# A block solve taken over columns from the last to the first, with seven of eight rounds of transposed inverses made while it runs

## The edit

The solve now goes from column 31 down to column 1, with the system scaled by rows rather than by columns, so that the inverse's columns are final from the last on. TensorE makes the rounds in the order 7 to 0, each as soon as its columns are final, the last one after the projection of the second unit. The first unit's product and taps stand between columns 4 and 3 on VectorE. ScalarE copies 6 rounds and VectorE 2 (5 and 3 before), and ScalarE's rounding of the second unit's weights comes after its second copy. The load of those weights is issued ahead of the last store of gate rows. Two buffers change places in `arena`.

```diff
-        nm, o = view(0, GB, 2, P)
+        pq0, o = view(0, GB, 2, P)
         tst, o = view(o, GB, SB)
-        pq0, o = view(o, GB, 2, P)
+        nm, o = view(o, GB, 2, P)
+        vc, o = view(o, GB, P)
+        vs, o = view(o, GB, P)
         pq1, o = view(o, GB, 2, P)
-        vc, o = view(o, GB, P)
-        vs, o = view(o, GB, P)
...
-        INV_BANKS = (3, 4, 5, 6, 7)
+        INV_BANKS = (4, 5, 6, 7, 3)
-        BY_ACT = 5
+        BY_ACT = 6
+        NEAR = 9
+        LAST = 3
...
-                for i in range(2):
-                    store_zs(NU // 2 - 2 + i, i)
+                store_zs(NU // 2 - 2, 0)
                 sp.wait_ge(z_mm, NU * (g + 1))
                 apart(sp)
                 load_v(1, 1)
+                store_zs(NU // 2 - 1, 1)
...
-        def substitute(eng, g):
-            per_group = 2 * (SB - 1)
-            for j in range(SB - 1):
-                rows = SB - 1 - j
-                shape = [P, NSB, rows, j + 1]
-                prod = early[:, 2560:2560 + NSB * rows * (j + 1)].rearrange("p (b i c) -> p b i c", b=NSB, i=rows)
-                col = sysT[:, j + 1:SB, :, j].rearrange("p i b -> p b i").unsqueeze(3).to_broadcast(shape)
-                row = inv[:, :, j, 0:j + 1].unsqueeze(2).to_broadcast(shape)
-                below = inv[:, :, j + 1:SB, 0:j + 1]
+        def solved(g, k):
+            return g * 2 * (SB - 1) + 2 * (SB - k)
+
+        def substitute(eng, g, columns):
+            for k in columns:
+                rows = SB - k
+                shape = [P, NSB, rows, k]
+                scratch = early[:, 2560:2560 + NSB * rows * k] if k >= NEAR else arena[:, 3200:3200 + NSB * rows * k]
+                prod = scratch.rearrange("p (b i c) -> p b i c", b=NSB, i=rows)
+                col = inv[:, :, k:SB, k].unsqueeze(3).to_broadcast(shape)
+                row = sysT[:, k, :, 0:k].unsqueeze(2).to_broadcast(shape)
+                left = inv[:, :, k:SB, 0:k]
...
                 eng.tensor_tensor(prod, col, row, ALU.mult).then_inc(b_v, 1)
-                eng.tensor_tensor(below, below, prod, ALU.subtract).then_inc(b_v, 1)
+                eng.tensor_tensor(left, left, prod, ALU.subtract).then_inc(b_v, 1)
...
-                pool.wait_ge(b_v, 2 * (SB - 1) * (g + 1))
+                pool.wait_ge(b_v, solved(g, NEAR))
...
-                round_vz(ld_wv, v_proj, v_hi, g * NU + 1, 1, 0, 0)
-                for i in range(2):
-                    act.wait_ge(st_zs[i], 16 * (NU // 4) * (g + 1) + 16)
-                apart(act)
...
-                act.wait_ge(b_v, 2 * (SB - 1) * (g + 1))
+                act.wait_ge(b_v, solved(g, NEAR))
                 vtap0(0, n0)
-                for r in range(BY_ACT):
-                    inverse_out(r)
-                act.wait_ge(b_itr, EVAC * (g + 1))
+                for m in range(2):
+                    inverse_out(m)
+                round_vz(ld_wv, v_proj, v_hi, g * NU + 1, 1, 0, 0)
+                for m in range(2, 4):
+                    inverse_out(m)
+                for i in range(2):
+                    act.wait_ge(st_zs[i], 16 * (NU // 4) * (g + 1) + 16)
                 apart(act)
+                for m in range(4, BY_ACT):
+                    inverse_out(m)
...
-                        betT[:, :, 4 * r:4 * r + 4].rearrange("p a i -> p i a").unsqueeze(3)
-                        .to_broadcast([P, 4, NSB, SB]), ALU.mult).then_inc(b_sys, 1)
+                        betT[:, :, :].unsqueeze(1).to_broadcast([P, 4, NSB, SB]), ALU.mult).then_inc(b_sys, 1)
...
-                substitute(nc.vector, g)
+                substitute(nc.vector, g, range(SB - 1, LAST, -1))
...
-                dve.wait_ge(b_v, 2 * (SB - 1) * (g + 1))
-                apart(dve)
                 n_part(0, 0)
                 for tap in range(1, TAPS):
                     vtap(0, 0, n0, tap)
+                substitute(nc.vector, g, range(LAST, 0, -1))
...
-                pe.wait_ge(b_v, 2 * (SB - 1) * (g + 1))
-                pe.wait_ge(z_act, 2 * NU * (g + 1) + 4)
-                apart(pe)
-                for r in range(EVAC):
-                    if r >= 5:
-                        pe.wait_ge(b_inv, g * BY_ACT + r - 4)
+                def inverse_rows(m):
+                    r = EVAC - 1 - m
+                    pe.wait_ge(b_v, solved(g, 4 * r + 1))
+                    if m == 4:
+                        pe.wait_ge(z_act, 2 * NU * (g + 1) + 4)
+                    if m >= 5:
+                        pe.wait_ge(b_inv, g * BY_ACT + m - 4)
+                    apart(pe)
                     for c in range(4):
-                        ins = nc.tensor.transpose(bank(INV_BANKS[r % 5], 4, P)[:, c, :],
+                        ins = nc.tensor.transpose(bank(INV_BANKS[m % 5], 4, P)[:, c, :],
                                                   inv[:, :, :, 4 * r + c].rearrange("p a i -> p (a i)"), ident[:, :])
                     ins.then_inc(b_itr, 1)
+                for m in range(EVAC - 1):
+                    inverse_rows(m)
                 for k in range(DK):
                     vproj(n0 + 1, k)
+                inverse_rows(EVAC - 1)
```

More of the change, by code:

```diff
@@ L390, in _ @@
             phase_d_sync(nc, sp, DV, x1_dram, ctx_in)
-        def substitute(eng, g):
-            per_group = 2 * (SB - 1)
-            for j in range(SB - 1):
-                rows = SB - 1 - j
-                shape = [P, NSB, rows, j + 1]
-                prod = early[:, 2560:2560 + NSB * rows * (j + 1)].rearrange("p (b i c) -> p b i c", b=NSB, i=rows)
-                col = sysT[:, j + 1:SB, :, j].rearrange("p i b -> p b i").unsqueeze(3).to_broadcast(shape)
-                row = inv[:, :, j, 0:j + 1].unsqueeze(2).to_broadcast(shape)
-                below = inv[:, :, j + 1:SB, 0:j + 1]
-                if j:
-                    eng.wait_ge(b_v, g * per_group + 2 * j)
+        def solved(g, k):
[9 more added lines that the diff above has]
+                left = inv[:, :, k:SB, 0:k]
+                if k < SB - 1:
+                    eng.wait_ge(b_v, solved(g, k + 1))
                 eng.tensor_tensor(prod, col, row, ALU.mult).then_inc(b_v, 1)
-                eng.wait_ge(b_v, g * per_group + 2 * j + 1)
-                eng.tensor_tensor(below, below, prod, ALU.subtract).then_inc(b_v, 1)
+                eng.wait_ge(b_v, solved(g, k) - 1)
+                eng.tensor_tensor(left, left, prod, ALU.subtract).then_inc(b_v, 1)
         @block.gpsimd
@@ L699, in round_out, with inverse_out @@
                     nc.scalar.copy(gh, g32).then_inc(c_round, 1)
-                def inverse_out(r):
-                    act.wait_ge(b_itr, g * EVAC + r + 1)
-                    nc.scalar.copy(diagI[:, 4 * r:4 * r + 4, :], bank(INV_BANKS[r % 5], 4, P)).then_inc(b_inv, 1)
-                act.wait_ge(b_v, 2 * (SB - 1) * (g + 1))
-                vtap0(0, n0)
-                for r in range(BY_ACT):
-                    inverse_out(r)
-                act.wait_ge(b_itr, EVAC * (g + 1))
+                def inverse_out(m):
+                    r = EVAC - 1 - m
+                    act.wait_ge(b_itr, g * EVAC + m + 1)
+                    nc.scalar.copy(diagI[:, 4 * r:4 * r + 4, :], bank(INV_BANKS[m % 5], 4, P)).then_inc(b_inv, 1)
+                act.wait_ge(b_v, solved(g, NEAR))
+                apart(act)
+                vtap0(0, n0)
+                for m in range(2):
[5 more added lines that the diff above has]
+                    act.wait_ge(st_zs[i], 16 * (NU // 4) * (g + 1) + 16)
                 apart(act)
+                for m in range(4, BY_ACT):
+                    inverse_out(m)
                 vsilu(n0)
@@ L994, in group @@
                 apart(dve)
-                for r in range(BY_ACT, EVAC):
-                    dve.wait_ge(b_itr, g * EVAC + r + 1)
-                    nc.vector.tensor_copy(diagI[:, 4 * r:4 * r + 4, :], bank(INV_BANKS[r % 5], 4, P)).then_inc(b_late, 1)
+                for m in range(BY_ACT, EVAC):
+                    r = EVAC - 1 - m
+                    dve.wait_ge(b_itr, g * EVAC + m + 1)
+                    nc.vector.tensor_copy(diagI[:, 4 * r:4 * r + 4, :], bank(INV_BANKS[m % 5], 4, P)).then_inc(b_late, 1)
                 dve.wait_ge(b_inv, BY_ACT * (g + 1))
```

## The computation

```python
state = state * exp(g_t)
kv_pred = einsum('bhk,bhkv->bhv', k_t, state)
delta = b_t * (v_t - kv_pred)
state = state + einsum('bhk,bhv->bhkv', k_t, delta)
out_t = einsum('bhk,bhkv->bhv', q_t, state)
```

## Where the time went without the edit

| | us |
|---|---|
| time before, median of 3 (2456.71 to 2463.17) | 2461.53 |
| the profiled execution's own time | 2465.08 |
| its span | 2463.3 |
| PE busy | 2190.4 (89%) |
| DVE busy | 1940.9 (79%) |
| ACT busy | 1445.5 (59%) |
| POOL busy | 1085.4 (44%) |

### Profiler output for the unedited kernel

The page is one execution under the profiler, slowest core; times in us unless marked ns, Lnnn a source line. Parts: engine busy times, 40 slices in busy tenths (PEclk is TensorE's granted clock), DMA queues, the critical chain, the costliest instruction groups (busy, mean ns, idle before and its releaser), DMA issues. The chain is left out here.

```text
span 2463.3 us, 53414 instructions
## 1 busy us (share of the span) xinstructions
PE 2190.4 (89%) x15692; PEld 1572.9 (64%) x15709; DVE 1940.9 (79%) x2879; ACT 1445.5 (59%) x3044; POOL 1085.4 (44%) x1200
## 2 busy tenths in 40 slices
PE   5889999978988999978899999889899999578886
PEld 2654777754645777745647777646457777467774
DVE  4889788856988888747897888569878888689996
ACT  3867555535966555537775555459655555236665
POOL 0440555530622555513504555406215555366761
PEclk9989999979999999979999999789989999889998
DMA  1115121111133111211061112111341211300000
GB/s 30 47 37 195 47 60 60 60 44 45 41 114 118 60 60 60 64 40 39 28 202 50 61 62 62 44 43 43 100 131 51 60 60 58 121 22 29 25 14 16
DMA packets 170286, 154.05 MB, mean 63 GB/s; under 512 B 13648, under 2 KB 145296, under 8 KB 170192
## 3 DMA queue, kind: packets, MB, share of 16 engines
q1 hardware_dynamic: 167888, 150.78, 19.6%
q10 hardware_dynamic: 2304, 2.10, 0.2%
HBM read 115.08 MB, written 37.75 MB: 62 GB/s over the span
## 5 line engine op out<-in xcount | busy, mean ns | idle before, releaser
L454 POOL TENSOR_TENSOR diag<-gam,kkm x208 | 162.5, 781 | 327.4 <-ACT arena L614 249.9
L949 DVE SCALAR_TENSOR_TENSOR arena<-ps,convwb,arena 128x508 f32<-128x508 f32 (+2 forms) x384 | 283.8, 739 | 28.3 <-ACT arena L671 7.5
L504 POOL TENSOR_TENSOR gl<-arena,gh 128x512 fp32r<-128x512 f32 x128 | 163.4, 1276 | 278.2 <-ACT gh L699 278.2
L699 ACT CAST gh<-arena 128x512 fp32r<-128x512 f32 x128 | 79.2, 619 | 337.5 <-DVE arena L985 337.5
L833 DVE SCALAR_TENSOR_TENSOR arena<-ps,convwb,arena 128x508 f32<-128x508 f32 (+2 forms) x384 | 255.1, 732 | 0.0
L1126 PE MATMUL ps<-xh,wh 128*128 128x512 f32 x512 | 221.0, 432 | 30.8 <-DVE wl L855 24.9
L441 POOL TENSOR_TENSOR wl<-w_raw,wh 128x256 fp32r<-128x256 f32 x128 | 95.1, 743 | 314.9 <-ACT wh L577 314.9
L1249 PE MATMUL ps<-arena 32*32 32x224 f32 (+3 forms) x4096 | 219.4, 314 | 0.0
L973 DVE TENSOR_TENSOR arena<-arena,ps 32x512 f32<-32x512 f32 x128 | 88.9, 694 | 161.7 <-PE ps L1263 161.7
L1126 PE MATMUL ps<-xl,wh 128*128 128x512 f32 x512 | 203.1, 397 | 0.0
L1126 PE MATMUL ps<-xh,wl 128*128 128x512 f32 x512 | 201.7, 394 | 0.0
(11 more groups left out here) (241 smaller groups left out, 5583.8 us busy)
## 6 DMA issues: line engine op xcount, KB each, us to landing
w_raw<-in_L_attn_W_qkv SPq DMA_DIRECT2D x256, 128.0 KB, 2.4
zs_scratch<-diag SPq DMA_DIRECT2D x64, 512.0 KB, 2.8
arena<-zs_scratch SPq DMA_DIRECT2D x128, 256.0 KB, 2.8
wo<-in_L_attn_W_out SPq DMA_DIRECT2D x128, 128.0 KB, 2.1
diag<-in_L_attn_W_z SPq DMA_DIRECT2D x64, 128.0 KB, 2.4
w_raw<-in_L_attn_W_z SPq DMA_DIRECT2D x32, 128.0 KB, 2.5
zw<-in_L_attn_W_z SPq DMA_DIRECT2D x32, 128.0 KB, 2.3
gam<-in_x SPq DMA_DIRECT2D x4, 512.0 KB, 4.6
```

Of the source, the lines that this page charges most:

```text
L454: pool.tensor_tensor(diag[q, bass.ds(kh * 2 * GB, 2 * GB), :].rearrange("p (h b) t -> p h b t", h=2), gam[q, bass.ds(2 * kh, 2), :, q], kk ...
L504: pool.tensor_tensor(gl, g32, gh.bitcast(F32), ALU.subtract).then_inc(c_low, 1)
L949: nc.vector.scalar_tensor_tensor(acc, bank(2, GB, P)[:, :, 0:P - tap], convwb[:, tap, bass.ds(2 * kh + h + 2 * KH, 1)], acc, ALU.mult, ALU ...
```

## Expected

The prediction took the path through VectorE's solve, TensorE's eight transpose rounds and the first unit's start as the bound: 1.9 less 0.2 gives 1.7 us per group, 6.8 for four, so 2461.5 becomes about 2455 us, range 2449 to 2461.

## Measured

New time over old: 1.0072, so slower.

The changed kernel takes 2478.06 us (median of 5 runs, 2474.47 to 2480.49) against 2461.53 (2456.71 to 2463.17): ratio 1.0072, 95% interval 1.0057 to 1.0086. It is slower by about 16.5 us. The profiled execution took 2480.49 us, with a span of 2478.8.

What follows compares the result with a forecast made beforehand.

Steps and rivals of the forecast that it cites:

- a pipeline that moves forward as a whole: Everything after the solve: claimed simply to start earlier, with the remaining solve not shortened and no larger gain in sight.
- the rounds' own size: TensorE's transposes after the solve: one round remains, put at 5.44 / 8 = 0.7 us, ending near 1821.0 instead of 1822.9.
- the term for the end of the solve: VectorE, fourth group: after 1814.67 come product 0.69, taps 2.30 and last three columns 2.65, so the solve ends at 1820.3.
- The taps no longer queue behind the weights: First unit's taps on VectorE: claimed to take 2.30 us, free of the 3.37 us wait for weights.
- the arithmetic of the solve: VectorE's solve: sizes kept, so given the same time; first 28 columns end at 1814.67, where the 448-element step ended.
- dearer operand patterns: Way to a slower kernel: each of a solve's 62 steps costs 0.1 us more, 24.8 us in all; slower chance 0.08.
- The load for unit 2: Weights load before ScalarE's copy of the first unit's products: claimed still to wait for all eight rounds of transposes.
- The 3.0 us from the rounds to the copy of the first unit's products: From the end of TensorE's rounds to ScalarE's copy: claimed to stay 3.0 us, hiding any further gain in VectorE's copies.
- the 6.8 forecast: Total gain claimed over four groups: 1.7 us each, 6.8 us, taking 2461.5 to about 2455 us.
- the 1.7 us a group: Gain claimed per group: rounds end 1.9 us earlier, less some 0.2 us for handing over.

## Afterwards

### Why the prediction was wrong

The main cause is TensorE's clock in the first units of each group's third stage. The prediction held that what follows the solve "is a pipeline that moves forward as a whole", and so priced nothing for a change of its pace. That step failed. The first four units took 36.4 to 37.6 us in each group instead of 31.0 to 36.4, 16.1 us more over the four groups, at a mean granted clock of 0.78 to 0.81 where the kernel before had 0.95, 1.00, 1.00 and 0.81. The measured loss is 16.5 us. With unused matmuls in TensorE's idle time before the first unit, and nothing else changed, the clock was 1.00 in all four groups and the same units took 31.5 us each time. That fill was too long and held the last round of transposes back by 2.2 us, and the kernel still came down from 1.0072 to 1.0027 of the kernel before; a shorter fill came to 0.9994, with the clock held in two groups of four. In that one run, four units of the same program took 30.9 to 31.0 us at a clock of 1.00, 36.4 at 0.81 and 39.5 at 0.74.

What TensorE did before its clock fell: in the kernel before, in three of the groups, it waited 3.2 to 3.3 us for the solve, and the fall came in the eight rounds of transposes behind that wait: they took 5.4 us at a mean granted clock of 0.67, and the projection behind them, which led into the first unit, ran at 1.00 again. In the changed kernel seven rounds, now at 1.00, and a projection were over early, and TensorE was idle for 2.0 to 2.3 us, made one round of 0.7, was idle for 1.0 and then began the unit, and the fall came in the first units. So the kernel before had paid for its idle time in the transposes, ahead of the units. The prediction read the 5.4 us as the rounds' own size, 0.7 each; at full clock seven of them took 3.29, and the one left alone took 0.7 all the same. Moving work to where an engine was waiting anyhow took away what kept it busy just before the stage that needs it most.

The Trainium skill says on the page "TensorE: Matmul & The Clock Gate", section "What's actually happening", that "the default state is throttled, and activity releases the throttle". The traces agree: behind the idle time the granted clock was 0.50 (1.2 GHz) over much of the first units (from 778 to 790 us in the second group), and 1.00 (2.4 GHz) where the long fill took the idle time's place. They do not show what decides a single group: with the shorter fill the clock held in two groups and fell in two, and in the kernel before, the first four units kept it in two groups, lost some of it in the first (0.95) and more in the fourth (0.81).

The second step that failed is the term for the end of the solve. The prediction put product, taps and last three columns at 0.69 + 2.30 + 2.65 us behind column 4, and so the last round 1.9 us earlier in each group. In the fourth group it came 1.3 us earlier, in the other three 0.7 to 1.5 us later, reckoned from the start of the second stage. Two terms were missing:

- GpSimd's own product of the first unit, released at column 9 by the change, ran beside column 3, and the product of that column took 1.46 to 1.63 us instead of 0.52. With GpSimd held until the solve's end it took 0.51 in all groups. The Trainium skill's page "SBUF — State Buffer", section "Who interferes with whom", says that a VectorE instruction with two SBUF inputs contends with a GpSimd instruction that reads SBUF, and that the port pair which the two share is an exclusive lock. The trace agrees: both operands of the slowed product lie in SBUF, and it ended some 0.4 us behind GpSimd's (772.17 and 771.79 in the second group). In the kernel before the same product of GpSimd ran beside taps that read PSUM and one SBUF tensor, and three taps took 2.30 us, as they do in the changed kernel.
- In three groups VectorE waited 1.5 to 1.6 us for the first tap. The taps no longer queue behind the weights, as the prediction said, but behind the end of TensorE's gate rows, which it did not set against the earlier start. The wait is not there in every execution: with the long fill it came in no group, with GpSimd held in one.

What held: the arithmetic of the solve kept its size (0.62 us for 448 elements, before and after), so the way in which the prediction saw the time go up, dearer operand patterns with 2480 us, did not occur, though its number was near. The load for unit 2 (the third unit) still waited for all eight rounds and was rounded 2.5 us behind them (1835.53 and 1838.06 in the fourth group). The 3.0 us from the rounds to the copy of the first unit's products stayed in three groups (2.9 to 3.0); in the fourth it became 3.8, and there the copy waited for TensorE's slow products and no longer for the load.

The gain itself was there to be had. With GpSimd held and nothing else changed, the second stage became 7.0 us shorter in sum than before (290.6 and 297.5), close to the 6.8 forecast, although VectorE still waited for the tap in one group; the four units took 133.9 us instead of 130.8, and the whole 1.0009 (0.9995 to 1.0022) of the kernel before. With a short fill and GpSimd held, the changed order took 0.9964 (0.9949 to 0.9980), 8.9 us less; that this is near the forecast is in good part luck, as the clock was full in all four groups of that run, and in two of four before: 7.1 us of its gain lie in the four units and 3.2 in the second stage. With the taps put behind the last column and nothing filled, it took 0.9979 (0.9962 to 0.9997). What decides whether the clock falls in a group stays open.

### What to carry to other kernels

When work is moved off TensorE's path to an earlier idle time, look at what TensorE does in the microseconds before the next dense stage: a lone short burst between two waits can cost that stage its clock, and here the slower units (36.4 us instead of 31.0) outweighed the 1.7 us a group that the move was to save. Read the granted clock by stretches, cut at the same instruction in both kernels, before any other explanation of a slower stage. And when a release is made earlier, ask what the released engine will run beside: here a GpSimd product of 1.3 us beside a VectorE one with two SBUF inputs put 0.9 to 1.1 us on VectorE's path.

### What was not expected of the hardware

- Idle gaps of 2.0 to 2.3 and 1.0 us around a burst of 0.7 went with a fall of the clock in all four groups; gaps of 0.3 to 0.5 and 0.2 us with a fall in two of four. A wait of 3.2 to 3.3 us ahead of eight rounds of transposes went with a fall inside those rounds, over before the units began.
- The price of the clock was nearly the same in every kernel: the four units took 30.9 to 31.0 us at 1.00 (31.5 in the run with the long fill), 32.5 at 0.95, 36.4 at 0.81 and 39.5 at 0.74.
- A matmul of 128x512 in f32 from `kkm` and `ident` shows as two matmul records of 0.45 us each (ten records in 4.45 us for five instructions).
